# An embedding MLP by scanned tables, row gathers and row copies: an earlier scan, 67 scanned lookups, 13 copied tiles, and multiplies of zeros at the start

**Profiler page.** How to read it: one execution, slowest core, us unless ns; L and a number is a source line. 1 busy time by engine, 2 the same in 40 slices (tenths; PEclk the granted TensorE clock), 3 DMA queues, 4 the chain that set the end, 5 groups by cost and what they waited for, 6 DMA issues and landing times.

```text
span 483.4 us, 9460 instructions
## 1 busy us (share of the span) xinstructions
PE 455.8 (94%) x2230; PEld 393.9 (81%) x2230; DVE 290.9 (60%) x331; ACT 90.0 (19%) x154; POOL 356.7 (74%) x380
## 2 busy tenths in 40 slices
PE   0997999999899999999899999999899999999974
PEld 0886888898788888888788888889788888888843
DVE  3679767566745765665665666666674655465400
ACT  3622022121300221221300221201300000000041
POOL 5777777777777777777777777777777777777771
PEclk9999999999999999999999999999999999999996
DMA  8863344344423343433344443324333333333541
GB/s 220 189 175 26 29 64 67 28 65 68 66 28 66 67 57 37 65 67 33 64 65 67 28 67 65 67 28 65 29 28 29 29 29 27 28 28 27 25 28 12
DMA packets 21922, 27.26 MB, mean 56 GB/s; under 512 B 10245, under 2 KB 12293, under 8 KB 21866
## 3 DMA queue, kind: packets, MB, share of 16 engines
q0 software_dynamic: 12000, 12.31, 30.8%
q1 hardware_dynamic: 8522, 13.94, 10.1%
q10 hardware_dynamic: 1344, 0.39, 0.4%
HBM read 26.61 MB, written 0.01 MB: 55 GB/s over the span
## 4 chain that ended last, share of the span: by engine, by line
PE 48%; POOL 32%; issue 12%; DVE 3%; DMA 2%; ACT 1%; POOLq 0%; ACTq 0%; DVEq 0%
PE pick_ps L558 37%; POOL x L318 28%; PE h_ps L620 5%; POOL x_kept L318 4%; PE h_ps L558 3%; PE xt_ps L609 2%; DMA field_ids<-n_r_sparse_features_dram 1%; DVE picked L378 1%; DVE low L357 1%; ACT xt_ps L498 1%; DMA x_kept<-L_rec_sparse_tables_dram,field_rows 1%; PE spread_ps L551 1%; DVE x_kept L386 0%; PE spread_ps L629 0%; ACT high L491 0%
## 5 line engine op out<-in xcount | busy, mean ns | idle before, releaser
L318 POOL DMA_INDIRECT x<-L_rec_sparse_tables_dram,field_rows x320 | 303.2, 947 | 97.6 <-issue 97.0
L558 PE MATMUL pick_ps<-high,mask 128*128 128x448 f32 x868 | 323.4, 373 | 10.2 <-DVE picked L378 6.8
L558 PE MATMUL pick_ps<-low,mask 128*128 128x448 f32 x868 | 317.3, 366 | 0.0
L378 DVE TENSOR_TENSOR picked<-pick_ps,one_hot 128x448 f32<-128x448 f32 x124 | 116.4, 942 | 140.0 <-PE pick_ps L558 138.7
L558 PEld LDWEIGHTS pick_ps<-high,mask 128*128 128x128 f32 x868 | 163.3, 188 | 25.9 <-DVE low L357 5.6
L558 PEld LDWEIGHTS pick_ps<-low,mask 128*128 128x128 f32 x868 | 163.6, 188 | 11.7
L506 ACT COPY xt<-xt_ps 128x512 f32<-128x512 f32 (+1 forms) x59 | 33.3, 564 | 327.4 <-PE xt_ps L609 327.4
L386 DVE TENSOR_REDUCE x_kept<-picked 128x64 f32<-128x896 f32 x64 | 69.3, 1085 | 2.1
L366 DVE TENSOR_TENSOR mask<-spread_ps,held 128x896 fp32r<-128x896 f32 x64 | 69.1, 1080 | 1.0 <-PE spread_ps L551 1.0
L620 PE MATMUL h_ps<-xt,w 128*128 128x512 f32 (+1 forms) x118 | 61.6, 604 | 3.4 <-ACT xt L506 3.4
L357 DVE TENSOR_TENSOR low<-xt_ps,high 128x448 fp32r<-128x448 f32 x56 | 34.7, 619 | 20.5 <-ACT xt_ps L498 20.5
(11 more groups left out here) (37 smaller groups left out, 68.5 us busy)
## 6 DMA issues: line engine op xcount, KB each, us to landing
x_kept<-L_rec_sparse_tables_dram SPq DMA_DIRECT2D x768, 0.2 KB
table<-L_rec_sparse_tables_dram SPq DMA_DIRECT2D x28, 392.0 KB
x_kept<-L_rec_sparse_tables_dram ACTq DMA_DIRECT2D x384, 0.2 KB
x<-L_rec_sparse_tables_dram,field_rows POOLq DMA_INDIRECT x320, 3.3
w<-in_L_rec_W_dram SPq DMA_DIRECT2D x1, 896.0 KB, 10.4
table<-L_rec_sparse_tables_dram SPq DMA_DIRECT2D x16, 52.5 KB
table<-L_rec_sparse_tables_dram SPq DMA_DIRECT2D x12, 56.0 KB
x_kept<-L_rec_sparse_tables_dram,field_rows POOLq DMA_INDIRECT x23, 3.4
```

Source lines behind the costliest of these rows:

```text
L318: nc.gpsimd.indirect_dma_start(out=to, out_offset=None, in_=source, in_offset=bass.IndirectOffsetOnAxis(ap=rows, axis=0), element_offset=o ...
L378: nc.vector.tensor_tensor(picked[n % 2][:, :, s].rearrange("p e s -> p s e"), banks_of(n)[k][:, :half].rearrange("p (s e) -> p s e", e=emb ...
L558: mm = nc.tensor.matmul(banks_of(n)[b][:, :half], mask[n % MASKS][:, k, :], part[i % PARTS][:, b * half:(b + 1) * half], start=(k == 0 and ...
```

**Starting point.**

| | before |
|---|---|
| median of 3 runs | 485.42 us |
| the profiled execution | 485.32 us |
| its span in the trace | 483.4 us |
| TensorE matmuls busy | 455.8 us (94%) |
| VectorE busy | 290.9 us (60%) |
| GpSimd busy | 356.7 us (74%) |
| granted TensorE clock, 0 to 460 us | 1.00 |
| granted TensorE clock, 460 to 483 us | 0.81 |

**Computes.**

```python
ue = user_emb[user_ids]
ie = item_emb[item_ids]
se = jax.vmap(lambda t, idx: t[idx], in_axes=(0, 1), out_axes=1)(sparse_tables, sparse_features)
se = se.reshape(se.shape[0], -1)
concat = jnp.concatenate([ue, ie, se], axis=-1)
h = jax.nn.relu(concat @ W1 + b1)      # W1 is 1792 x 128
raw = h @ W2 + b2
return jax.nn.sigmoid(raw)
```

**Patch.** Field 21 becomes a fifth scanned table for its first three tiles, and its other thirteen tiles are copied row by row, so GpSimd gathers 368 lookups instead of 375. Offsets of the row copies are worked out on 13 partitions between the first low parts and rearranged into one partition by a DMA, instead of on one partition after the first scans. The ids of the scanned fields are prepared ahead of the others and in five operations, the first mask waits for one spread matmul instead of four, and the first three scans start with the high part alone. In the first seven slices the halves of a table slice go through two PSUM banks instead of one. W1 is loaded later. TensorE multiplies zeros twice while the ids come in and once beside the first mask. At a table's last tile the second half's selection is taken before the last split. After the last scan, transposes alternate between two banks, the closed sums of the last group of tiles are copied to SBUF and brought back by one multiply per tile, and each single tile has its own bank, ReLU and output product.

```diff
-SCANS = [25, 24, 23, 22]
+SCANS = [25, 24, 23, 22, 21]
+LAST_TILES = 3
 SINGLE_FIELD = 21
-SP_TILES, ACT_TILES = 6, 3
+SP_TILES, ACT_TILES = 8, 5
...
-BLOCKS = [(0, t) for t in range(SP_TILES + ACT_TILES)]
+BLOCKS = [(0, t) for t in range(LAST_TILES, LAST_TILES + SP_TILES + ACT_TILES)]
...
-    scan = [(a, t) for a in range(tables) for t in range(tiles)]
+    scan = [(a, t) for a in range(tables) for t in range(tiles if a < tables - 1 else LAST_TILES)]
...
-    copy_beside = [n for n in range(MASKS + 1, len(scan) - 8) if (n + 1) % tiles]
     frees = {a * tiles + tiles - 1 for a in range(tables - 1)}
+    copy_beside = [n for n in range(MASKS, len(scan) - 6) if n not in frees]
+    split_beside = {i: n for n, slices in split_at.items() for i in slices}
+    load_beside = [split_beside.get(i - LOADS, 0) for i in range(tables * SLICES)] + [len(scan)]
...
+        def spread_of(m):
+            return h_ps[0] if m == 0 else spread_ps
...
+        def half_home(i, h):
+            return spread_ps if 2 <= i < SLICES and h == 1 else xt_ps
+        def turned_in(j):
+            return pick_ps[0] if j in left and (j - left[0]) % 2 else xt_ps
+        def sum_of(j):
+            if j not in alone:
+                return h_ps[jobs[j][1] // TOGETHER]
+            return ([pick_ps[1]] + [h_ps[q] for q in others])[alone.index(j)]
+        nothing = picked[0][:].rearrange("p e s -> p (e s)")[:, :TOGETHER * P]
+        sums = table[0][:, :TOGETHER * P]
...
+            sp.dma_start(numbers[:], scan_numbers).then_inc(numbers_loaded, DMA_INC)
+            sp.dma_start(eye[:], ident).then_inc(eye_loaded, DMA_INC)
+            shares = P * SP_TILES // SP_ROWS
+            done = 0
...
-                if i == LOADS - 1:
+                if i == SLICES - 1:
                     sp.dma_start(w1[:], W1.rearrange("(c p) n -> p c n", p=P)).then_inc(w1_loaded, DMA_INC)
-                    sp.dma_start(single_ids[:], scan_order_ids).then_inc(single_ids_loaded, DMA_INC)
                     sp.dma_start(b1_col[:], b1.rearrange("(p a) -> p a", a=1)).then_inc(head_loaded, DMA_INC)
                     sp.dma_start(w2_col[:], W2).then_inc(head_loaded, DMA_INC)
                     sp.dma_start(b2_all[:], b2.rearrange("(a n) -> a n", a=1).broadcast_to([P, 1])).then_inc(head_loaded, DMA_INC)
+                if i == SLICES + LOADS - 2:
+                    sp.wait_ge(single_step, 4)
+                    sp.dma_start(single_offsets.rearrange("a (t p) -> a t p", p=P), single_at[:]).then_inc(offsets_ready, DMA_INC)
                 if i >= SLICES + LOADS - 1:
-                    sp.wait_ge(offsets_ready, 1)
-                    loads = range(SLICES + LOADS - 1, tables * SLICES)
-                    shares = P * SP_TILES // SP_ROWS
-                    early = shares * 3 // 4
-                    end = early * (i - loads[0] + 1) // len(loads) if i < loads[-1] else shares
-                    for n in range(early * (i - loads[0]) // len(loads), end):
+                    if done == 0:
+                        sp.wait_ge(offsets_ready, DMA_INC)
+                    end = shares * load_beside[i + 1] // len(scan)
+                    for n in range(done, end):
                         row_copies(sp, mybir.EngineType.SP, n * SP_ROWS, SP_ROWS)
+                    done = end
...
-                dve.wait_ge(ids_spread, max(m + 1, MASKS))
+                dve.wait_ge(ids_spread, 1 if m == 0 else max(m + 1, MASKS))
...
+            nc.vector.memset(nothing, 0.0).then_inc(zeros_ready, 1)
             dve.wait_ge(pair_loaded, 2 * DMA_INC)
             wrapped(pair_ids[:], wrap_pairs[:], vocab, 0)
             nc.vector.tensor_scalar(pair_rows[:], wrap_pairs[:], 0.0, float(vocab - 1), ALU.max, ALU.min).then_inc(pair_rows_ready, 1)
+            dve.wait_ge(numbers_loaded, DMA_INC)
+            nc.vector.scalar_tensor_tensor(out=held[:], in0=numbers[:, REACH:REACH + 1].broadcast_to([P, SLICES]), scalar=SLICES / REACH,
+                                           in1=numbers[:, :SLICES], op0=ALU.mult, op1=ALU.add).then_inc(scan_step, 1)
+            middle_of = (REACH - 1) / 2
+            nc.vector.tensor_scalar(middle[:], numbers[:, :REACH], middle_of, None, ALU.subtract).then_inc(scan_step, 1)
             dve.wait_ge(fields_loaded, DMA_INC)
-            wrapped(field_ids[:], wrap_fields[:], sparse_vocab, 2)
-            nc.vector.tensor_scalar(field_rows[:], wrap_fields[:], 0.0, float(sparse_vocab - 1), ALU.max, ALU.min).then_inc(field_rows_ready, 1)
-            nc.vector.tensor_scalar(wanted[:], wrap_fields[:, :, lowest:], 0.0, float(sparse_vocab - 1), ALU.max, ALU.min).then_inc(scan_step, 1)
-            dve.wait_ge(scan_step, 1)
-            nc.vector.tensor_scalar(reach_a[:], wanted[:], (REACH - 1) / 2, 1.0 / REACH, ALU.subtract, ALU.mult).then_inc(scan_step, 1)
-            dve.wait_ge(scan_step, 2)
-            nc.vector.tensor_scalar(reach_b[:], reach_a[:], MAGIC, None, ALU.add).then_inc(scan_step, 1)
+            scanned_ids = field_ids[:, :, lowest:]
+            nc.vector.tensor_scalar(near[:], scanned_ids, 0.0, float(sparse_vocab), ALU.is_lt, ALU.mult).then_inc(scan_step, 1)
             dve.wait_ge(scan_step, 3)
-            nc.vector.tensor_scalar(reach_f[:], reach_b[:], MAGIC, None, ALU.subtract).then_inc(scan_step, 1)
+            nc.vector.scalar_tensor_tensor(out=near[:], in0=near[:], scalar=middle_of, in1=scanned_ids,
+                                           op0=ALU.subtract, op1=ALU.add).then_inc(scan_step, 1)
             dve.wait_ge(scan_step, 4)
-            nc.vector.tensor_copy(reach_of[:], reach_f[:]).then_inc(scan_ready, 1)
-            dve.wait_ge(consts_loaded, 2 * DMA_INC)
-            nc.vector.tensor_scalar(held_first[:], numbers[:, REACH:REACH + 1], SLICES / REACH, None, ALU.mult).then_inc(scan_step, 1)
+            nc.vector.tensor_scalar(near[:], near[:], -middle_of, sparse_vocab - 1 - middle_of, ALU.max, ALU.min).then_inc(scan_step, 1)
             dve.wait_ge(scan_step, 5)
-            nc.vector.tensor_scalar(held[:], numbers[:, :SLICES], held_first[:, 0:1], None, ALU.add).then_inc(scan_step, 1)
+            nc.vector.tensor_scalar(reach_b[:], near[:], 1.0 / REACH, MAGIC, ALU.mult, ALU.add).then_inc(scan_step, 1)
             dve.wait_ge(scan_step, 6)
+            nc.vector.tensor_scalar(reach_of[:], reach_b[:], MAGIC, None, ALU.subtract).then_inc(scan_ready, 1)
             masks(0)
             low_part(0, 0)
+            masks(1)
             low_part(0, 1)
-            masks(1)
             masks(2)
             low_part(1, 0)
+            masks(3)
             low_part(1, 1)
-            masks(3)
-            for i in range(2, SLICES):
-                low_part(i, 0)
-                low_part(i, 1)
-            nc.vector.scalar_tensor_tensor(out=within[:], in0=reach_f[:], scalar=-float(REACH), in1=wanted[:],
+            low_part(2, 0)
+            low_part(2, 1)
+            nc.vector.tensor_scalar(wrap_fields[:], field_ids[:], 0.0, float(sparse_vocab), ALU.is_lt, ALU.mult).then_inc(index_step, 1)
+            low_part(3, 0)
+            dve.wait_ge(index_step, 3)
+            nc.vector.tensor_tensor(wrap_fields[:], wrap_fields[:], field_ids[:], ALU.add).then_inc(index_step, 1)
+            low_part(3, 1)
+            dve.wait_ge(index_step, 4)
+            nc.vector.tensor_scalar(field_rows[:], wrap_fields[:], 0.0, float(sparse_vocab - 1), ALU.max, ALU.min).then_inc(field_rows_ready, 1)
+            low_part(4, 0)
+            dve.wait_ge(scan_ready, 1)
+            nc.vector.scalar_tensor_tensor(out=within[:], in0=reach_of[:], scalar=-float(REACH), in1=near[:],
                                            op0=ALU.mult, op1=ALU.add).then_inc(scan_step, 1)
+            low_part(4, 1)
             dve.wait_ge(scan_step, 7)
             shape = [P, tiles * tables, REACH]
             nc.vector.tensor_tensor(one_hot[:].rearrange("p t a s -> p (t a) s"),
                                     within[:].rearrange("p t a -> p (t a)").unsqueeze(2).broadcast_to(shape),
-                                    numbers[:, :REACH].unsqueeze(1).broadcast_to(shape), ALU.is_equal).then_inc(scan_step, 1)
+                                    middle[:].unsqueeze(1).broadcast_to(shape), ALU.is_equal).then_inc(scan_step, 1)
+            low_part(5, 0)
+            dve.wait_ge(single_ids_loaded, DMA_INC)
+            nc.vector.tensor_scalar(single_rows[:], single_ids[:], 0.0, float(sparse_vocab), ALU.is_lt, ALU.mult).then_inc(single_step, 1)
+            low_part(5, 1)
+            dve.wait_ge(single_step, 1)
+            nc.vector.tensor_tensor(single_rows[:], single_rows[:], single_ids[:], ALU.add).then_inc(single_step, 1)
+            low_part(6, 0)
+            dve.wait_ge(single_step, 2)
+            nc.vector.tensor_scalar(single_rows[:], single_rows[:], 0.0, float(sparse_vocab - 1), ALU.max, ALU.min).then_inc(single_step, 1)
+            low_part(6, 1)
+            dve.wait_ge(single_step, 3)
```

(171 more changed lines are left out.)

29 lines of the change are left out of this document (13 added, 16 removed).

**Outcome.** Change in run time: +3.4%.

The changed kernel takes 502.13 us (501.76 to 502.74, 4 runs) against 485.73 us for the kernel before beside it: a ratio of 1.0339, 95% interval 1.0321 to 1.0357. It is slower by 16.4 us, and 502 lies outside the forecast range of 481 to 490 us.

The account below looks back on a forecast made before the run. TensorE was taken to bound the kernel to the scan's end, about 458 us; plus 17.4, less 5.5 and 4.5, gives near 466, with two more groups 468.5, plus a 17 us tail: about 486.0 us, range 481 to 490.

Parts of the forecast that it names:

- seven lookups off GpSimd: GpSimd's gathers: seven fewer at 1.25 us save 8.8 us, last lookup near 468, more than the tail can use.
- three onto TensorE: Scans on TensorE: three more, at about 5.8 us net each, cost 17.4 us.
- The start: Kernel start: first multiply near 9 instead of 12.77 us, first three scans done near 27 instead of 32.5, gaining 5.5 us.
- waits for picked products: TensorE's waits, 6.8 us in total: 2.4 go with the id arithmetic, half the rest remain; 4.5 us gained.
- way to the other side: Whole kernel: picked waits vanish, start gains 7 us, tail takes 15.5 us, giving 482.5 us; faster by over 0.2% had chance 0.37.
- The new tail: After the last scan: about 25.4 us shrinks to about 17, with about two full groups and four single tiles.

**Why the prediction was wrong.**

The forecast was 486.0 us (481 to 490), a little slower or the same; measured were 502.1 us. Point by point:

- **The main cause: the row copies were taken as free.** The forecast counted seven lookups off GpSimd and three onto TensorE, and never priced the four more tiles of row copies. SyncE issues one row in 0.40 us, so its eight tiles (1,024 rows) cost it about 411 us; it was busy without a wait from 35 to 478.1 us, and the group of tiles that holds its eighth one could be transposed only at 479.4 us. TensorE waited 6.9 us for it. With that one tile filled by a single DMA of 128 other rows the kernel took 489.5 us; with SyncE left with seven tiles and one tile more gathered by GpSimd, nothing left out, it took 492.3 us. The loss against the kernel before, 16.4 us, fell to 4.7 and 7.6 us, so 9 to 12 us go with one tile on SyncE. The trace of before had the price: 224 rows in 107.5 us (0.48 us each), and 45.4 us of idle time on SyncE at the end, where 256 more rows were to go, 123 us by that rate.
- **A second price came through TensorE's clock**, for which the forecast had no term. With TensorE idle from 472.6 us, the granted clock fell from 1.00 to 0.50 near 477 us and stayed there. From the late transposes to the end of the span it took 21.3 us, against 14.1 us in the kernel with one tile filled by a single DMA and 17.4 us in the one with a tile more gathered: so 7 us by the one and 4 us by the other. The clock also falls in tails without the wait, near 484 and 478 us in those two. The Trainium skill, "TensorE: Matmul & The Clock Gate", section "What's actually happening", says that the default state is throttled and that activity releases the throttle. The trace agrees with the first half, as the clock fell while TensorE was idle, and not with the second: TensorE counted as busy in all of the ten microseconds from 480 to 490 us, and the clock stayed at 0.50. Keeping TensorE busy for 7.0 us of the wait gave 499.6 us and not the expected 494.5; in the profiled execution the copies came later still and 2.7 us of idle time returned, so that run doesn't settle the price.
- **Up to the end of the last scan the sum came out near the trace, in part by luck.** The forecast had that end near 468.5 us; it came at 467.6, 9.7 us later than before. The start was to gain 5.5 us by the end of the first scans: the first multiply did come at 8.35 us (9 forecast), but the fourth scan began at 30.85 instead of 32.59 us, a gain of 1.7 us. TensorE did little between 8 and 12 us as it waited for masks, and its clock was 0.50 to 0.65 from 12 to 16 us, in spite of the zeros. Against that, the waits for picked products were to lose 4.5 of their 6.8 us and lost 6.1, and one full group more went into the scans, not two (some 1.3 us each). The forecast's own terms for the scans, the start and the waits add up to 465.4 us, where it wrote 466; those of its way to the other side give about 481.5 us and not 482.5. Neither slip decides anything.
- **The three scans are a loss by themselves.** Without the late copies the change is still slower than before by 5 to 8 us (489.5 and 492.3 us against 484.7 beside them): with one tile filled by a single DMA the last scan ends 10.8 us later than before, and the tail is only 6.5 us shorter. The kernel with one tile more gathered took 492.3 us; with two of the three added scans taken out of it, and their tiles gathered too, it took 484.6 us, the time of the kernel before.
- **The zeros as a help for the first scans: not borne out.** With six row-copied tiles on ScalarE, a kernel without them took 533.2 us against 534.7 with them, and selected its first product at 30.2 us, within the 29.8 to 31.4 us of the six kernels with them.
- **The new tail was nearly right only where the clock held.** The forecast had 17 us from the last scan to the end of the span. With one tile filled by a single DMA, and the clock at 1.00 until 484 us, it took 18.9 us (468.8 to 487.7), with three full groups left rather than two; with a tile more gathered, where the clock fell near 478 us, it took 22.2 us.
- **The named way to the other side** (all waits for picked products gone, 7 us gained at the start, 482.5 us) was half met: the waits went, and the start gained 1.7 us.

**What to carry to other kernels.**

An engine that issues many small DMAs has a budget like any other: count its rows, multiply by the time per row between two rows of its timeline (0.40 us on SyncE here), and compare with what is idle on it, because the profile's busy column doesn't count issuing. Spreading the work to another queue is no way out by itself: the tile that came 7 us too late from SyncE made the kernel 33 us slower still on ScalarE (534.7 against 502.1 us), which also does the copies between TensorE's steps. And a stall just before a tail of short multiplies can be paid twice, once as time and once as clock; here that was 7 us and some 4 to 7 us.

**What the runs showed of the hardware.**

- Issuing one row copy of 256 bytes with its offset from a register took SyncE 0.40 us (160 rows in 64.28 us; 0.48 us in the kernel before, 224 in 107.48, whose offset counted from the one table's start; no run separates what makes this difference) and ScalarE 0.40 to 0.42 us (16 in 6.4 to 6.7 us). The Trainium skill, "DMA: Bandwidth & Descriptors", section "Issuing engines are not separate DMA queues", says that issuing from several engines saves only the sequencer's time, "which is usually small relative to the DMA itself". Here it was not small: the last row copy was in place 1.3 us after SyncE was done with it (478.14 to 479.44 us), and 1,024 times 0.40 us was what bound the kernel.
- TensorE's clock fell not only when idle. In the kernel with one tile more gathered it went from 1.00 to 0.57 in the two microseconds to 480 us while TensorE counted as busy in 1.95 us of the two before and in all of these, first in output products of one column, then in the carried sums. In the kernel with 65 scans it went from 1.00 to 0.50 at 474 us with TensorE busy on both sides:

```profile
472.00:474.00 2.00, 2.00 (x20) 2.00 (x20) 0.00 (x0) 0.48 (x1) 0.00 (x0) 1.00 0.00 0
474.00:476.00 2.00, 2.00 (x11) 2.00 (x11) 0.00 (x0) 0.00 (x0) 0.00 (x0) 0.50 0.00 0
```

  The sequence of the first of these two kernels held 1.00 until about 484 us in the kernel with one tile filled by a single DMA. What decides between them is left open.
- Multiplying zeros before the first scans left no trace in the time. The first two scan multiplies took about 0.67 us with them in five of six kernels, and 1.12 us in the sixth and without them, but between 14 and 16 us TensorE did six or seven multiplies in all of them, where full speed gives eleven or twelve. The granted clock read 0.50 there in five traces, and 1.00 in the one without zeros and in one with them, at the same pace of multiplies: at the start of a trace a reading of 1.00 is not proof of full speed.
